# A mixture-of-experts and state-space block: the step-size product moved from PSUM to SBUF, and its two banks given to the expert matmuls

**Trace summary.** One profiled execution on the slowest core, in us unless ns is written; L12 is line 12 of the kernel. 1 busy time (PEld: TensorE's weight loads), 2 busy tenths in 40 slices (PEclk: granted clock), 3 DMA queues, 4 the chain that ended last, 5 costly groups with the idle time before them and its releaser, 6 DMA issues.

```text
span 638.5 us, 7335 instructions
## 1 busy us (share of the span) xinstructions
PE 523.0 (82%) x1903; PEld 335.1 (52%) x1903; DVE 442.5 (69%) x921; ACT 460.9 (72%) x723; POOL 411.9 (65%) x491
## 2 busy tenths in 40 slices
PE   2599868988997898976978896968994899959991
PEld 1598657555554445634635554525662655646650
DVE  3833049497978479898799998999997598531011
ACT  1556698989895898877998897857984688345430
POOL 1064116696698455999867897786999389911424
PEclk9889978999998998997998996977998699959997
DMA  8711022435254243434334333543343045003010
GB/s 240 201 34 43 20 85 77 113 69 109 55 159 65 45 135 100 132 103 114 81 104 126 100 106 99 127 109 99 100 149 99 19 148 148 1 1 101 8 43 16
DMA packets 39863, 58.75 MB, mean 92 GB/s; under 512 B 3383, under 2 KB 22517, under 8 KB 39821
## 3 DMA queue, kind: packets, MB, share of 16 engines
q1 hardware_dynamic: 39260, 58.14, 33.7%
q10 hardware_dynamic: 560, 0.15, 0.1%
HBM read 56.84 MB, written 1.44 MB: 91 GB/s over the span
## 4 chain that ended last, share of the span: by engine, by line
PE 34%; ACT 23%; POOL 17%; DVE 13%; issue 9%; SPq 3%; DMA 1%; POOLq 0%; DVEq 0%; ACTq 0%
PE work L1108 13%; ACT decay L997 5%; ACT hid L882 5%; PE work L1072 4%; PE work L1074 4%; PE work L1073 4%; POOL y_acc L537 3%; POOL seen_p L522 3%; POOL y_acc L535 3%; DVE state L770 2%; DVE drive L775 2%; ACT L997 2%; ACT L882 2%; PE bank L1165 2%; POOL acc L562 2%
## 5 line engine op out<-in xcount | busy, mean ns | idle before, releaser
L1108 PE MATMUL work<-hid,w 128*128 128x512 f32 (+1 forms) x576 | 239.0, 561 | 10.9 <-ACT hid L882 10.9
L882 ACT ACTIVATE hid<-work,cols 128x512 f32<-128x512 f32 (+1 forms) x288 | 176.0, 642 | 54.9 <-PE work L1074 52.8
L1108 PEld LDWEIGHTS work<-hid,w 128*128 128x128 f32 x576 | 110.6, 197 | 104.2 <-issue 79.1
L1072 PE MATMUL work<-x_hi,w_hi 128*128 128x512 f32 (+1 forms) x288 | 129.9, 451 | 28.1 <-ACT hid L882 15.9
L1073 PE MATMUL work<-x_lo,w_hi 128*128 128x512 f32 (+1 forms) x288 | 112.2, 389 | 0.0
L1074 PE MATMUL work<-x_hi,w_lo 128*128 128x512 f32 (+1 forms) x288 | 111.9, 388 | 0.0
L705 DVE SCALAR_TENSOR_TENSOR gated<-work,cols,cwB 128x512 f32<-128x512 f32 (+1 forms) x72 | 48.7, 686 | 88.9 <-PE work L1108 88.5
L562 POOL TENSOR_TENSOR acc<-acc,gated 128x512 f32<-128x512 f32 (+1 forms) x54 | 63.6, 1177 | 64.9 <-DVE gated L705 62.8
L522 POOL TENSOR_TENSOR seen_p<-state,bc 128x512 f32<-128x512 f32 (+1 forms) x80 | 84.9, 1062 | 21.2 <-DVE state L770 18.7
L997 ACT ACTIVATE decay<-dt,a_neg 128x512 f32<-128x512 f32 (+1 forms) x160 | 87.2, 624 | 2.7 <-DVE dt L738 2.4
L1072 PEld LDWEIGHTS work<-x_hi,w_hi 128*128 128x128 f32 x288 | 58.5, 203 | 58.1 <-ACT hid L882 25.8
(11 more groups left out here) (141 smaller groups left out, 665.7 us busy)
## 6 DMA issues: line engine op xcount, KB each, us to landing
bc<-bc_scratch SPq DMA_DIRECT2D x48, 512.0 KB, 5.0
cwB<-gate_scratch SPq DMA_DIRECT2D x28, 512.0 KB, 4.2
bc<-bc_scratch SPq DMA_DIRECT2D x32, 256.0 KB, 5.0
decay<-in_L_ffn_W SPq DMA_DIRECT2D x8, 256.0 KB, 4.6
w<-in_L_ffn_W SPq DMA_DIRECT2D x8, 256.0 KB, 5.7
cwB<-gate_scratch SPq DMA_DIRECT2D x8, 256.0 KB, 3.5
xs<-in_L_attn_hidden_states SPq DMA_DIRECT2D x3, 256.0 KB, 6.6
out<-xs SPq DMA_DIRECT2D x3, 256.0 KB, 2.4
```

The costliest lines, as they stand in the source:

```text
L882: s.activation(hid[:, e % 2 * M + m, 0:w], work[use % WB][:, 0:w], ACT.Gelu, bias=b1_col[:, e * M + m:e * M + m + 1]).then_inc(gelu_done, 1)
L1072: t_.matmul(dst, hi_w, hi_x, start=True, stop=False)
L1108: last = t_.matmul(work[use % WB][:, 0:w], w2[:, e, m, :], hid[:, e % 2 * M + m, 0:w], start=m == 0, stop=m == M - 1)
```

**Timings so far.**

- time, median of 3 (lowest to highest): 641.8 us (640.47 to 644.21)
- the profiled execution: its time, its span: 640.33 us, 638.5 us
- busy: TensorE, VectorE, ScalarE, GpSimd: 523.0, 442.5, 460.9, 411.9 us
- mean granted TensorE clock: 0.921

**Task.**

```python
# ffn: 8 experts, top 2, hidden width 512
w = softmax(x @ Wg + bg); top_w, top_idx = top_k(w, 2); top_w /= top_w.sum() + EPS_GATE
for e in range(8):
    h = gelu(x @ W1[e] + b1[e]); y = h @ W2[e] + b2[e]
    out = out + cw[:, e:e + 1] * y            # cw: top_w scattered, 0 elsewhere
ffn = layernorm(out) * gamma + beta
# attn: a Mamba mixer, 256 inner channels, 16 states
x, z = split(hidden @ in_proj_w);  x = silu(causal_conv(x) + ...)
dt_low, B, C = split(x @ x_proj_w);  dt = softplus(dt_low @ dt_proj_w + dt_bias)
h_t = exp(dt_t * A) * h_{t-1} + dt_t * B_t * x_t          # for each channel and state
y = sum_over_states(h * C) + D_param * x;  attn = (y * silu(z)) @ out_proj_w
# the block
x = x + 0.5 * ffn(layernorm(x)); x = x + attn(layernorm(x)); x = x + 0.5 * ffn(layernorm(x))
```

**Patch.** The product `dtu` of step size and mixer input moves from two PSUM banks to SBUF; the two banks join `work`, which becomes a ring of five; two of the 14 decay tiles pay for the space. W2 gets one semaphore for each expert, and half of it is loaded between the W1 halves, the rest and the mixer's weights behind the first spread of gates. The set-up of the mixer's weights on VectorE moves into slot 0, step 39. Of the very last pair the second half, and of the last slot half of the final affine, move from GpSimd to VectorE. The wait for the gates' store moves to the first spread. The tables of ticks are changed in many entries (one shown; the others alike).

```diff
-WB = 3
+WB = 5
-DEC = 14
+DEC = 12
-              6: (3, 3, 5, 5, 9, 10, 12, 13, 14),
-              7: (2, 3, 6, 7, 8, 11, 12, 15)}
+              6: (2, 3, 6, 7, 9, 12, 13, 14, 15),
+              7: (1, 1, 3, 7, 8, 11, 11, 13, 14, 15)}
...
+        dtu = sb("dtu", [P, H, UT])
...
-        dtu = [ctx.enter_context(nc.psum_tensor(f"dtu{i}", [P, UT], F32)) for i in range(H)]
...
+            load_w1((0, 1, 2, 3))
+            load_w2((0, 1))
+            load_w1((4, 5, 6, 7))
+            load_w2((2, 3))
...
-                    last = v.tensor_tensor(dtu[h][:, 0:w], dt[:, u % 2, h, 0:w], u_sb[:, h, 0:w], ALU.mult)
+                    last = v.tensor_tensor(dtu[:, h, 0:w], dt[:, u % 2, h, 0:w], u_sb[:, h, 0:w], ALU.mult)
...
-                v.tensor_tensor(a1, dtu[1][:, 0:w], bc[:, q % BCR, 0, 0:w], ALU.mult).then_inc(driven1, 1)
+                v.tensor_tensor(a1, dtu[:, 1, 0:w], bc[:, q % BCR, 0, 0:w], ALU.mult).then_inc(driven1, 1)
...
-                v.tensor_tensor(a0, dtu[0][:, 0:w], bc[:, q % BCR, 0, 0:w], ALU.mult).then_inc(driven0, 1)
+                v.tensor_tensor(a0, dtu[:, 0, 0:w], bc[:, q % BCR, 0, 0:w], ALU.mult).then_inc(driven0, 1)
...
+                if q == NQ - 1:
+
+                    wait(dve, added1, q)
+                    dve.wait_ge(scanned1, q + 1)
+                    v.tensor_tensor(seen_p[:, 0:w], state[:, q % 2, 0:w], bc[:, q % BCR, 1, 0:w], ALU.mult).then_inc(seen_p_made, 1)
+                    dve.wait_ge(seen_p_made, q + 1)
+                    v.tensor_tensor(y_acc[:, 1, 0:w], y_acc[:, 1, 0:w], seen_p[:, 0:w], ALU.add).then_inc(added1, 1)
...
+            def last_affine():
+                k, half = K - 1, tiles(K - 1) // 2
...
+                v.tensor_tensor(o, o, gb, ALU.mult).then_inc(affine_v, 1)
+                dve.wait_ge(affine_v, 1)
+                v.tensor_tensor(o, o, bb, ALU.add).then_inc(affine_v, 1)
+                dve.wait_ge(affine_v, 2)
+                v.tensor_tensor(x, x, o, ALU.add).then_inc(ffn_added_v, 1)
...
+                        if k == 0 and step == SETUP_AT:
+                            mixer_setup()
...
-                        decays_to(ahead)
+                        decays_to(min(ahead, pairs_before(TICKS * k + t) + DEC // H))
...
-                    if k == 0 and e == 0:
-                        pe.wait_ge(ld_w2, 16 * E)
+                    if k == 0:
+                        pe.wait_ge(ld_w2[e], 16)
```

More of the change, by code:

```diff
@@ L1 @@
 from contextlib import ExitStack
+from functools import lru_cache
 import concourse.bass as bass
@@ L16 @@
 EPS_GATE = 1e-8
-WB = 3
+WB = 5
 FIRST_NORMS = 6
 TAKEN = -3.0e38
-DEC = 14
+DEC = 12
 BCR = 4
+RE = 2
+SPREAD_AT = (1, 3, 11)
 LN2 = 0.6931471805599453
@@ L38 @@
 TICKS = 16
-PAIR_TICKS = {1: (10, 13, 14, 15),
[6 rows of a table removed]
+PAIR_TICKS = {1: (10, 12, 13, 15),
[6 rows of a table added]
 GAP = {0: 0, 7: 1, 8: 0}
 PRE = ("norm", "rstd", "apply", "turn", "x_hi", "split", "logits", "top", "exp", "rest", "turn_cw", "cw_copy", "spread")
-PRE_AT = {1: (40, 40, 43, 45, 46, 51, 53, 57, 59, 59, 61, 63, 60),
[5 rows of a table removed]
-OUT = ("turn_out", "norm", "rstd", "apply", "affine")
[L59 to L67, removed]
+PRE_AT = {1: (0, (36, 24, 35, 43, 42, 60, 52, 61, 51, 61, 64, 66, 64)),
[5 rows of a table added]
+SETUP_AT = 39
+OUT = ("turn_out", "norm", "rstd", "apply", "affine")
+OUT_AT = {0: (5, 8, 3, 12, 4),
+          1: (4, 4, 2, 12, 11),
+          2: (4, 2, 2, 7, 7),
+          3: (12, 8, 7, 11, 16),
+          4: (4, 2, 4, 15, 21),
+          5: (2, 4, 4, 18, 23),
+          6: (8, 6, 7, 17, 25),
+          7: (18, 20, 19, 20, 35),
+          8: (14, 31, 24, 23, 43)}
 FRONT = ("stats", "rstd", "apply", "turn", "xm_hi", "xm_lo", "in0", "x0", "in1", "x1", "in2", "z0", "in3", "z1",
          "x_proj", "low", "dt0", "dtr0", "dt1", "dtr1", "sp", "mix")
-FRONT_AT = {0: (1, (17, 21, 21, 23, 23, 17, 25, 23, 26, 24, 26, 24, 26, 26, 26, 27, 28, 28, 33, 32, 36, 39)),
[4 rows of a table removed]
-AFTER = ("proj", "m_add")
[L78 to L91, removed]
+FRONT_AT = {0: (1, (19, 23, 23, 25, 23, 23, 27, 25, 27, 25, 27, 25, 27, 29, 28, 29, 29, 29, 34, 33, 35, 38)),
[4 rows of a table added]
+AFTER = ("proj", "m_add")
+AFTER_AT = {0: (3, (0, 0)),
+            1: (3, (62, 63)),
+            2: (5, (17, 16)),
+            3: (6, (60, 63))}
+GATE_AT = {0: (15, 17),
+           1: (10, 12),
+           2: (11, 14),
+           3: (12, 15),
+           4: (10, 11),
+           5: (10, 15),
+           6: (12, 18),
+           7: (23, 23),
+           8: (5, 9)}
 def wait(eng, sem, value):
@@ L114, in macaron @@
     ROWS = NB1 + 3 * H + E
-    QUARTER = 2 * M + 2
-    USES = E // 2 * QUARTER
+    ROUND_USES = RE * M + RE
+    USES = E // RE * ROUND_USES
+    TURN = 2 * RE
     ADDS = E - 1
@@ L157, in macaron @@
     AT = sorted(TICKS * k + t for k, ts in PAIR_TICKS.items() for t in ts)
+    @lru_cache(None)
     def pairs_before(tick):
@@ L175, in macaron @@
     FRONT_STEPS = placed(FRONT_AT, FRONT)
-    PRE_STEPS = placed({i: (i - 1, steps) for i, steps in PRE_AT.items()}, PRE)
+    PRE_STEPS = placed(PRE_AT, PRE)
     OUT_STEPS = placed({i: (i + 1, steps) for i, steps in OUT_AT.items()}, OUT)
@@ L192, in gates_at @@
     def gates_at(k, step):
-        return [2 * j + i for j in range(E // 2) for i in (0, 1) if STEPS // (E // 2) * j + GATE_AT[k][i] == step]
+        return [RE * j + i for j in range(E // RE) for i in range(RE) if TURN * M * j + GATE_AT[k][i] == step]
     def w1_use(k, e, m):
-        return USES * k + QUARTER * (e // 2) + e % 2 * M + m
+        return USES * k + ROUND_USES * (e // RE) + e % RE * M + m
     def w2_use(k, e):
-        return USES * k + QUARTER * (e // 2) + 2 * M + e % 2
+        return USES * k + ROUND_USES * (e // RE) + RE * M + e % RE
     with ExitStack() as ctx:
@@ L237, in macaron @@
         xs = sb("xs", [P, NT, D])
-        hid = sb("hid", [P, 2 * M, UT])
+        hid = sb("hid", [P, RE * M, UT])
         cwB = sb("cwB", [P, 2, 2, UT])
@@ L309, in macaron @@
         ld_w1 = [sem(f"ld_w1_{e}") for e in range(E)]
-        ld_w2 = sem("ld_w2")
+        ld_w2 = [sem(f"ld_w2_{e}") for e in range(E)]
         ld_vec = sem("ld_vec")
@@ L348, in macaron @@
         ffn_added = sem("ffn_added")
+        affine_v = sem("affine_v")
+        ffn_added_v = sem("ffn_added_v")
         stored = sem("stored")
@@ L410, in _ @@
             sp.dma_start(wg_in, Wg).then_inc(ld_vec, 16)
[L411 to L417, removed]
-                sp.dma_start(x_unit(u), unit_rows(hidden, u)).then_inc(ld_x[u], 16)
@@ L419, in _, with load_w1, load_w2 @@
-            sp.dma_start(xp_sb[:, :, :], xp_w.rearrange("(h p) n -> p h n", p=P)).then_inc(ld_mamba, 16)
-            sp.dma_start(dtw_sb[:, :], dt_w).then_inc(ld_mamba, 16)
-            sp.dma_start(wout_sb[:, :, :], out_w.rearrange("(h p) n -> p h n", p=P)).then_inc(ld_mamba, 16)
+            def load_w1(es):
+                for e in es:
+                    sp.dma_start(w1_in[e], W1[e]).then_inc(ld_w1[e], 16)
+            def load_w2(es):
+                for e in es:
+                    sp.dma_start(w2[:, e], W2[e].rearrange("(m p) d -> p m d", p=P)).then_inc(ld_w2[e], 16)
@@ new lines, in load_x, with load_rest @@
+            def load_x(u):
+                sp.dma_start(x_unit(u), unit_rows(hidden, u)).then_inc(ld_x[u], 16)
+            load_w1((0, 1, 2, 3))
+            load_w2((0, 1))
+            load_w1((4, 5, 6, 7))
+            load_w2((2, 3))
+            def load_rest():
+                load_w2((4, 5, 6, 7))
+                for u in range(1, NU):
+                    load_x(u)
+                sp.dma_start(win_in, in_w).then_inc(ld_mamba, 16)
+                sp.dma_start(convw_in, conv_w.rearrange("(a c) k -> a (c k)", a=1).to_broadcast([P, DI * KC])).then_inc(ld_mamba, 16)
+                sp.dma_start(xp_sb[:, :, :], xp_w.rearrange("(h p) n -> p h n", p=P)).then_inc(ld_mamba, 16)
+                sp.dma_start(dtw_sb[:, :], dt_w).then_inc(ld_mamba, 16)
+                sp.dma_start(wout_sb[:, :, :], out_w.rearrange("(h p) n -> p h n", p=P)).then_inc(ld_mamba, 16)
@@ L423, in store_gates @@
             def store_gates(k):
                 sp.wait_ge(cwT_made, k + 1)
-                sp.dma_start(cw_dram[k % 2, :, 0:tokens(k)], cwT[:, 0:tokens(k)]).then_inc(cw_stored, 16)
-                sp.wait_ge(cw_stored, 16 * k + 16)
+                sp.dma_start(cw_dram[k, :, 0:tokens(k)], cwT[:, 0:tokens(k)]).then_inc(cw_stored, 16)
             def spread(k, j):
+                if j == 0:
+                    sp.wait_ge(cw_stored, 16 * k + 16)
                 wait(sp, gate_done, E * k + 2 * (j - 2) + 2)
@@ L430, in spread @@
                 n = tokens(k)
-                src = cw_dram[k % 2, 2 * j:2 * j + 2, 0:n].rearrange("(a e) c -> a e c", a=1).to_broadcast([P, 2, n])
+                src = cw_dram[k, 2 * j:2 * j + 2, 0:n].rearrange("(a e) c -> a e c", a=1).to_broadcast([P, 2, n])
```

(103 more changed lines are left out.)

**Forecast.** VectorE was taken to bound the kernel where the wide pairs stand, 258 to 496 us, busy 217.7 of 238 us. 641.8 + 28 (turns) - 12 (gains) gave about 657 us; 656 us was predicted, 632 to 680.

**Outcome.** The kernel now needs 6.5% more time.

The kernel after takes 686.13 us (median of 4, 681.39 to 687.47) against 641.13 us before: a ratio of 1.0655, 95% interval 1.0611 to 1.0699. It is slower by 45 us. The profiled execution has a span of 683.9 us. VectorE's busy time rose from 442.5 to 522.3 us, GpSimd's from 411.9 to 450.5 us, TensorE's from 523.0 to 540.6 us.

A forecast was written before the change was run, and what follows sets the result against it.

The forecast's parts named there:

- The mechanism: Drive multiplies, all 160: with both operands in SBUF, each takes turns with GpSimd instead of taking 690 ns.
- the sign: The product making dtu, same size, both operands in SBUF, takes 1185 ns in the mean against the drive multiplies' 690 ns.
- the sum of the turns: Cost of VectorE and GpSimd waiting for each other: +25 us from 258 to 496 us, +3 us for remaining pairs.
- +25 us: Wide pairs, 258 to 496 us: VectorE's +19 us and GpSimd's +22 us feed each other, taken together as +25 us.
- +3 us for the remaining pairs: Pairs outside the 258 to 496 us stretch: their multiplies' turns with GpSimd add 3 us.
- half of VectorE's 39 us of waiting: Wide stretch: 78 multiplies wait 0.495 us each, 39 us; VectorE's idle 20 us can take half, leaving +19 us.
- GpSimd's part: Wide stretch: GpSimd kept out 78 times 0.69 us, 54 us, with 32 us idle: +22 us.
- The gains: Five banks cut W1's bank waits, -9 us, some at the start; halves moved to VectorE at the end, -3 us.
- The second multiply: Second drive multiply of each pair: counted, like the first, at 0.495 us of VectorE waiting.
- The strongest way to the other side: New tick tables place multiplies where GpSimd idles, near 690 ns; half of 28.1 us bank waits goes: 625 us; faster 0.27.

**Why the prediction had the direction and missed the size.**

656 us was forecast, 632 to 680, and 686.1 us was measured. The main cause of the 45 us: the 160 multiplies that start the scans now read both operands from SBUF, and 100 of them take longer than undisturbed: they wait for the GpSimd instruction that is running, as GpSimd then waits for them. These waits are called the turns here. With the product moved to SBUF in the old kernel, with the 12 decay tiles that this needs and nothing else, the time was 691.1 us; with 12 tiles alone it was 644.4 us. So the move costs 46.7 us. All the rest of the change gains: with the multiplies' other operand read from PSUM the new kernel took 631.1 us, 11.6 us less than the old one.

- *The mechanism* was forecast and holds. The six old instructions that make the product, with both operands in SBUF, took 1185 ns where the multiplies took 690 ns, and that was the sign. As multiplies of that kind the wide ones take 990 and 1533 ns, 1262 ns in the mean: 0.57 us of wait each where 0.495 us was forecast.
- *The step that failed is the sum of the turns: "+25 us" for 258 to 496 us of the old kernel, where most of the wide pairs (512 columns) stand, and "+3 us for the remaining pairs", 28 us in all, against 46.7 us in the old order and 55.0 us (686.1 less 631.1) in the new.* It failed in two ways. First, half of VectorE's 39 us of waiting was to vanish in 20 us of idle time. It did not: in units 2 and 3 the stage grew by 28.6 us as VectorE's busy time grew by 31.7 us, so 3 us were absorbed. VectorE's idle time in that stage is nearly the same with the turns and without, 13.4 and 16.5 us: it was not room that waits could fill. Second, the remaining pairs, half of the 80 and more, were priced at 3 us together. But the stage of unit 4 grew by 20.0 us and that of the 32 narrow pairs (256 columns) by 7.7 us (the first part of unit 4's lay inside the stretch that was counted). The narrow pairs' multiplies alone take 18.4 us more than before, 45.4 against 27.0 us. What the last pairs lose goes to the end: in the kernel after, the chain that ended last runs from the last pair's scans, which end at 597.6 us, through the output projection and the norm to the last slot's first W1 tile at 616.9 us.
- *GpSimd's part* was too large: it was to be kept out for 54 us in that one stretch, and in the old order its busy time rose by 40.6 us over the whole run (410.5 us with 12 tiles alone, 451.1 us with the product moved too). What failed is what idle time was to take of the waits, not the waits. The small slips do not matter here: 37 wide pairs stand in the stretch, not 39, and the forecast's sum, 641.8 + 28 - 12, is 657.8 us.
- *The gains* were forecast as 12 us: 9 us from W1's waits for a bank, some of it at the start, and 3 us at the end. The 11.6 us above were measured on a kernel that leaves out the product with B; five of its 80 pairs still take turns. W1's waits fell by 10.5 us there (28.1 to 17.6 us), and the time from the last pair to the end by 2.5 us (88.7 to 86.2 us). The start gained nothing: the first gating came at 27.1 us instead of 30.9, but the first product of step size and mixer input at 89.1 us instead of 87.6. And beside the turns the rest of the change was worth only 5 to 6 us, from 691.1 us with the move and its 12 tiles alone (1.0743 of the old kernel's time) to 686.1 us with everything (1.0655), although W1's waits fell from 50.9 to 31.1 us between these two. So 12 us could not simply be taken off what the turns cost. In the kernel as it is, the waits that VectorE's gating ends are 21.0 us, against 9.8 us without the turns, for the gating that frees a bank stands in VectorE's list behind the longer multiplies.
- *The second multiply* of a pair was priced like the first. It waits 0.84 us, the first 0.30 us, for GpSimd's next instruction starts between the two. With the second one's operand alone put back into PSUM, and four banks, the kernel took 652.4 us.
- *The strongest way to the other side*, that new tables place the multiplies where GpSimd is idle, did not occur: the old tables give 1009 and 1545 ns, the new ones 990 and 1533 ns.

**What to carry to other kernels.**

Before an operand moves from PSUM to SBUF, look in the trace for an operation of the same engine that already has both operands in SBUF, and compare it with its neighbours while GpSimd works: that difference is a first price of each one (here 0.495 us, and 0.57 us was measured), and GpSimd is held up too. On the engine that sets the pace of a stage, added waits lengthen the stage nearly one for one: 31.7 us of waits made 28.6 us, where 16.9 us made 7.7 us in a stage in which the engine had more idle time. That idle time may be set against waits only where what ends it does not move with them is argued from this and not shown by a run. PSUM may be worth more as an operand's place that keeps two engines apart than as another bank of a ring: here the two banks and the rest of the change gained 11.6 us without the turns and 5 to 6 us beside them, not told apart by a run, and the place cost 47 to 55 us.

**What was not expected of the hardware.**

Two multiplies in a row do not keep GpSimd out: its waiting instruction runs between them, so the second takes longer (1533 ns) than the first (990 ns). A GpSimd instruction that takes 1.29 us undisturbed takes 1.72 us when it stands between two such multiplies, and ends 1.12 us after the first of them.
TensorE's granted clock, in the rows a mean over time at its two levels of 1.2 and 2.4 GHz (1.00 is 2.4), also fell in the longer stages: 0.88 in units 2 and 3, where TensorE was busy for 189.2 of 234.4 us, against 0.95 without the turns, where it was busy for 177.6 of 205.8 us. Over the whole run the first of the three wide W1 matmuls of a tile takes 495 against 473 ns in the mean. How much of the loss came by way of the clock no run separates; VectorE was busy for 221.1 of the 234.4 us.
